# Expert rows written to token order inside the expert loop, in place of a gather by slot after it

### Which function is being tuned?

```python
logits = x_flat @ gate_w.T
scores = jax.nn.softmax(logits, axis=-1)
_, topk_ids = jax.lax.top_k(scores, NUM_EXPERTS_PER_TOK)        # 2 of 8
in_topk = jax.nn.one_hot(topk_ids, E, dtype=x.dtype).sum(axis=1)
w = scores * in_topk
gu = jnp.einsum('nh,eih->nei', x_flat, experts_gate_up)
g, u = (gu[..., :I], gu[..., I:])                               # I = 352
h = jax.nn.silu(g) * u
expert_out = jnp.einsum('nei,ehi->neh', h, experts_down)
out = jnp.einsum('neh,ne->nh', expert_out, w)
shared = jax.nn.silu(x_flat @ shared_gate_w.T) * (x_flat @ shared_up_w.T) @ shared_down_w.T
out = out + jax.nn.sigmoid(x_flat @ shared_expert_gate_w.T) * shared
```

### Which lines change?

The slot row grows from 256 to 260 numbers; number 256 carries the row's place in the output, choice * 2048 + token. Unused slots carry a number beyond row 4096. As a token's row goes out twice with two numbers, the scatter into the slots is done choice by choice: the first 16 DMAs have landed before the number is written anew and the other 16 start. In the loop GpSimd copies the 128 numbers of a tile out of the loaded rows, which from then on holds up the next load into that buffer, and writes the results with an indirect DMA to the rows they name. After the loop SyncE loads the rows in order, with 8 direct DMAs of 512 KB, two for each quarter of the tokens.

```diff
+DW = D + 4
-                pool.wait_ge(zeros_ready, 1)
+                nc.gpsimd.iota(sb.spare[:, :, :], pattern=[[P, SLOT_TILES], [0, DW - D]], base=2 * N,
+                               channel_multiplier=1).then_inc(zeros_ready, 1)
+                pool.wait_ge(zeros_ready, 2)
+                pool.dma_start(dram.xs.rearrange("(r p) d -> p r d", p=P)[:, :, D:DW],
+                               sb.spare[:, :, :].bitcast(F32)).then_inc(zeroed, 16)
...
-            def store(it, u):
-                sp.wait_ge(y_kept, it * 4 + (u + 1 + 2))
-                sp.dma_start(slot_tile(scr.ys, it, u), m.y[:, u, :]).then_inc(y_stored[u], 16)
-
             def body(it, first, last):
-                for u in range(4):
-                    if u < step_tiles(last):
-                        sp.wait_ge(x_turned, it * 4 + (u + 1))
-                        sp.dma_start(m.xg[:, u, :], slot_tile(scr.xs, it, u)).then_inc(xg_loaded[u], 16)
-                    if not first:
-                        store(it - 1, u)
-                for u in range(step_tiles(last) if last else 0):
-                    store(it, u)
+                for u in range(step_tiles(last)):
+                    sp.wait_ge(x_turned, it * 4 + (u + 1))
+                    sp.wait_ge(id_kept, it * 4 + (u + 1))
+                    sp.dma_start(m.xg[:, u, :], slot_tile(scr.xs, it, u)).then_inc(xg_loaded[u], 16)
             tiles(sp, body)
+            for u in range(4):
+                sp.wait_ge(y_stored[u], 16 * (ST // 4 - (0 if u < LAST_STEP else 1)))
+            for b in range(B):
+                for c in range(2):
+                    sp.dma_start(m.yg[c][:, QT * b:QT * (b + 1), 0:D],
+                                 scr.ys[c * N + b * S:c * N + (b + 1) * S, :].rearrange("(t p) d -> p t d", p=P)
+                                 ).then_inc(y_loaded[b], 16)
...
-            for t in range(TT):
-                for c in range(2):
+            for c in range(2):
+                if c == 1:
+                    pool.wait_ge(scattered, 16 * TT)
+                    nc.gpsimd.iota(sb.tok[:, :, D].bitcast(I32), pattern=[[P, TT]], base=N,
+                                   channel_multiplier=1).then_inc(rows_named, 1)
+                    pool.wait_ge(rows_named, 3)
+                for t in range(TT):
                     pool.indirect_dma_start(
                         out=scr.xs, out_offset=bass.IndirectOffsetOnAxis(ap=m.slot[:, c, t:t + 1], axis=0),
                         in_=sb.tok[:, t, :], in_offset=None).then_inc(scattered, 16)
-            for t in range(TT):
-                for c in range(2):
-                    pool.indirect_dma_start(
-                        out=m.yg[c][:, t, :], out_offset=None, in_=scr.ys[0:USED_TILES * P, :],
-                        in_offset=bass.IndirectOffsetOnAxis(ap=m.slot[:, c, t:t + 1], axis=0)
-                    ).then_inc(y_gathered[t // QT], 16)
+            def keep_id(it, u):
+                pool.wait_ge(xg_loaded[u], (it + 1) * 16)
+                if it:
+                    pool.wait_ge(y_stored[u], it * 16)
+                nc.gpsimd.tensor_copy(m.id[:, u:u + 1], m.xg[:, u, D:D + 1].bitcast(U32)).then_inc(id_kept, 1)
+
+            def scatter_y(it, u):
+                pool.wait_ge(id_kept, it * 4 + (u + 1 + 4))
+                pool.wait_ge(y_kept, it * 4 + (u + 1 + 2))
+                pool.indirect_dma_start(
+                    out=scr.ys, out_offset=bass.IndirectOffsetOnAxis(ap=m.id[:, u:u + 1], axis=0),
+                    in_=m.y[:, u, :], in_offset=None).then_inc(y_stored[u], 16)
+
+            def body(it, first, last):
+                for u in range(step_tiles(last)):
+                    keep_id(it, u)
+                    if u:
+                        scatter_y(it, u - 1)
+                    elif not first:
+                        scatter_y(it - 1, 3)
+                if last:
+                    scatter_y(it, LAST_STEP - 1)
...
-                dve.wait_ge(y_gathered[b], 16 * 2 * QT)
+                dve.wait_ge(y_loaded[b], 16 * 2)
...
             def keep_y(it, u):
                 dve.wait_ge(down_done, it * 4 + (u + 1 + 2))
-                dve.wait_ge(y_stored[u], (it + 1) * 16)
+                dve.wait_ge(id_kept, it * 4 + (u + 1 + 4))
...
-        sb.tok = buf("tok", [P, TT, D], F32)
+        sb.tok = buf("tok", [P, TT, DW], F32)
-        scratch.xs = dram("slots_in", [SLOT_TILES * P, D], F32)
-        scratch.ys = dram("slots_out", [SLOT_TILES * P, D], F32)
+        scratch.xs = dram("slots_in", [SLOT_TILES * P, DW], F32)
+        scratch.ys = dram("slots_out", [2 * N + SLOT_TILES * P, D], F32)
```

More of the change, by code:

```diff
@@ L321, in normalise @@
                 for t in range(QT * b, QT * b + QT):
-                    nc.vector.tensor_scalar(sb.tok[:, t, :], sb.x[:, t, :], sb.mv[:, t, 0:1], sb.rstd[:, t:t + 1],
+                    nc.vector.tensor_scalar(sb.tok[:, t, 0:D], sb.x[:, t, :], sb.mv[:, t, 0:1], sb.rstd[:, t:t + 1],
                                             ALU.subtract, ALU.mult).then_inc(norm_done, 1)
@@ L558, in normalise @@
                 dve.wait_ge(sums_ready, hg * B + b + 1)
-                dst = sb.tok[:, b * QT:(b + 1) * QT, :].rearrange("p t (g f) -> p g t f", g=GROUPS)
+                dst = sb.tok[:, b * QT:(b + 1) * QT, 0:D].rearrange("p t (g f) -> p g t f", g=GROUPS)
                 nc.vector.tensor_tensor(
@@ L658, in body @@
                     pool.dma_start(dram.xs.rearrange("(g r p) d -> g p r d", g=GROUPS, p=P)[
-                        bass.ds(hg, 1), :, :, :].rearrange("g p r d -> (g p) r d"),
+                        bass.ds(hg, 1), :, :, 0:D].rearrange("g p r d -> (g p) r d"),
                         sb.zeros[:, :].unsqueeze(1).to_broadcast([P, SLOT_TILES // GROUPS, D])).then_inc(zeroed, 16)
@@ L850, in normalise @@
                     k = B * g + b
-                    nc.vector.tensor_scalar(tile_of(sb.tok, g)[:, b, :], tile_of(sb.x, g)[:, b, :], sb.mv[:, k, 0:1],
+                    nc.vector.tensor_scalar(tile_of(sb.tok, g)[:, b, 0:D], tile_of(sb.x, g)[:, b, :], sb.mv[:, k, 0:1],
                                             sb.rstd[:, k:k + 1], ALU.subtract, ALU.mult).then_inc(norm_done, 1)
@@ L967, in _ @@
                     pool.wait_ge(hid_added, 2 * (v - 1))
-                nc.gpsimd.tensor_scalar(hs, sb.tok[:, 2 * v:2 * v + 2, :], f.gate, None, ALU.mult).then_inc(f.scaled, 1)
+                nc.gpsimd.tensor_scalar(hs, sb.tok[:, 2 * v:2 * v + 2, 0:D], f.gate, None, ALU.mult).then_inc(f.scaled, 1)
                 pool.wait_ge(f.scaled, v + 1)
@@ L1025, in mixture_phase @@
     y_stored = [sem(f"y_stored{i}") for i in range(4)]
-    y_gathered = [sem(f"y_gathered{b}") for b in range(B)]
+    y_loaded = [sem(f"y_loaded{b}") for b in range(B)]
+    id_kept, rows_named = sem("id_kept"), sem("rows_named")
     y_added = sem("y_added")
@@ L1054, in _ @@
         def _(sp):
-            for u in range(4):
-                sp.nop().then_inc(y_stored[u], 16)
             for e in range(E):
@@ L1068, in slot_tile @@
                     bass.ds(it, 1), u, :, :].rearrange("i p d -> (i p) d")
-            def store(it, u):
-                sp.wait_ge(y_kept, it * 4 + (u + 1 + 2))
-                sp.dma_start(slot_tile(scr.ys, it, u), m.y[:, u, :]).then_inc(y_stored[u], 16)
             def body(it, first, last):
-                for u in range(4):
-                    if u < step_tiles(last):
-                        sp.wait_ge(x_turned, it * 4 + (u + 1))
-                        sp.dma_start(m.xg[:, u, :], slot_tile(scr.xs, it, u)).then_inc(xg_loaded[u], 16)
-                    if not first:
-                        store(it - 1, u)
-                for u in range(step_tiles(last) if last else 0):
-                    store(it, u)
-            tiles(sp, body)
+                for u in range(step_tiles(last)):
+                    sp.wait_ge(x_turned, it * 4 + (u + 1))
+                    sp.wait_ge(id_kept, it * 4 + (u + 1))
+                    sp.dma_start(m.xg[:, u, :], slot_tile(scr.xs, it, u)).then_inc(xg_loaded[u], 16)
+            tiles(sp, body)
+            for u in range(4):
[5 more added lines that the diff above has]
+                                 ).then_inc(y_loaded[b], 16)
             for b in range(B):
@@ L1107, in _ @@
             pool.nop().then_inc(x_turned, 4)
-            pool.wait_ge(zeroed, 16 * (H // HG))
-            pool.wait_ge(slots_ready, 1)
-            for t in range(TT):
-                for c in range(2):
+            pool.nop().then_inc(id_kept, 4)
+            nc.gpsimd.memset(sb.tok[:, :, D:DW], 0.0).then_inc(rows_named, 1)
+            pool.wait_ge(rows_named, 1)
+            nc.gpsimd.iota(sb.tok[:, :, D].bitcast(I32), pattern=[[P, TT]], base=0,
+                           channel_multiplier=1).then_inc(rows_named, 1)
+            pool.wait_ge(rows_named, 2)
+            pool.wait_ge(zeroed, 16 * (H // HG + 1))
+            pool.wait_ge(slots_ready, 1)
+            for c in range(2):
+                if c == 1:
```

(23 more changed lines are left out.)

### Where does the old version spend its time?

How to read it: one execution, slowest core, us unless ns; L and a number is a source line. 1 busy time by engine, 2 the same in 40 slices (tenths; PEclk the granted TensorE clock), 3 DMA queues, 4 the chain that set the end, 5 groups by cost and what they waited for, 6 DMA issues and landing times. The chain is left out here.

```text
span 1059.9 us, 21384 instructions
## 1 busy us (share of the span) xinstructions
PE 969.8 (91%) x7727; PEld 554.2 (52%) x7728; DVE 577.3 (54%) x1698; ACT 481.8 (45%) x660; POOL 563.7 (53%) x566
## 2 busy tenths in 40 slices
PE   6989999999978989899999999989949999999926
PEld 3644444444464445544444444775526777777514
DVE  4867888888471127778888888344402222222125
ACT  2437777778641103377777787431101222322100
POOL 3468999999628302599999999400560000000640
PEclk9979999999988998989999999969969999999967
DMA  8573837382002513562424341218230112211322
GB/s 294 201 202 59 217 57 217 60 218 49 16 22 93 170 49 99 166 142 57 107 58 107 59 106 27 84 34 293 72 107 6 60 59 67 62 59 50 89 74 80
DMA packets 87571, 107.33 MB, mean 101 GB/s; under 512 B 10032, under 2 KB 69816, under 8 KB 87480
## 3 DMA queue, kind: packets, MB, share of 16 engines
q1 hardware_dynamic: 77208, 85.91, 29.9%
q0 software_dynamic: 4416, 13.64, 3.9%
q10 hardware_dynamic: 5856, 6.56, 1.9%
HBM read 76.84 MB, written 29.23 MB: 100 GB/s over the span
## 5 line engine op out<-in xcount | busy, mean ns | idle before, releaser
L604 ACT ACTIVATE pT<-ps 128x1024 f32<-128x1024 f32 x256 | 248.3, 1023 | 94.1 <-PE ps L476 93.9
L642 POOL TENSOR_TENSOR xT<-nmax,xT 128x512 f32<-128x512 f32 x192 | 195.7, 1042 | 20.1 <-DVE nmax L544 19.8
L642 POOL TENSOR_TENSOR s<-nmax,s 128x512 f32<-128x512 f32 x192 | 196.5, 1041 | 15.9 <-DVE nmax L544 11.8
L544 DVE CUSTOM_DVE_ANT_0 xT<-ps,bias 128x512 f32<-128x512 f32 x256 | 166.5, 688 | 41.8 <-PE ps L463 37.4
L544 DVE CUSTOM_DVE_ANT_0 s<-ps,bias 128x512 f32<-128x512 f32 x256 | 166.0, 688 | 40.7 <-PE ps L463 39.4
L463 PE MATMUL ps<-ks,qs 97*128 97x512 bf16 (+1 forms) x512 | 162.3, 397 | 7.9 <-DVE nmax L544 3.2
L491 PE MATMUL ps<-pT,vq 128*32 128x512 f32 x1024 | 135.8, 607 | 2.4
L1120 POOL DMA_INDIRECT tok<-slots_out,slot x16 | 15.2, 950 | 199.3 <-DMA slots_out<-y 194.8
L1138 PE MATMUL ps<-xT,sgu 128*128 128x512 f32 (+1 forms) x192 | 89.7, 625 | 24.8 <-DVE h L1391 24.0
L1187 PE MATMUL ps<-gu,xgT 128*128 x312 | 98.8, 460 | 0.7 <-ACT xgT L1270 0.7
L463 PEld LDWEIGHTS ps<-ks,qs 97*128 97x128 bf16 (+1 forms) x512 | 30.7, 98 | 127.4 <-DVE nmax L544 65.2
(11 more groups left out here) (159 smaller groups left out, 1220.9 us busy)
## 6 DMA issues: line engine op xcount, KB each, us to landing
bias<-in_bias SPq DMA_DIRECT2D x16, 1024.0 KB, 6.5
qk_scratch<-parts SPq DMA_DIRECT2D x64, 128.0 KB
qs<-qk_scratch SPq DMA_DIRECT2D x32, 192.0 KB, 3.4
ks<-qk_scratch SPq DMA_DIRECT2D x32, 192.0 KB, 4.0
gu<-in_gate_up SPq DMA_DIRECT2D x8, 704.0 KB, 9.6
slots_in<-zeros POOLq DMA_DIRECT2D x4, 1280.0 KB, 6.5
xg<-slots_in SPq DMA_DIRECT2D x39, 128.0 KB, 2.0
slots_out<-y SPq DMA_DIRECT2D x39, 128.0 KB
```

Source lines behind the costliest of these rows:

```text
L544: nc.vector.tensor_tensor_reduce(at.s[m % 4][:, qt, :], sb.ps[:, ring_bank(tile_place[u - 1 + hg * 64]), :], at.bias[:, j if per_head_bias ...
L604: nc.scalar.activation(at.pT[:, slot(m // HG, m % HG), 2 * half:2 * half + 2, :], sb.ps[:, 2 + 2 * half:4 + 2 * half, :], ACT.Exp).then_in ...
L642: nc.gpsimd.tensor_tensor(s, at.nmax[:, m % 4, qt:qt + 1].to_broadcast([P, S]), s, ALU.subtract).then_inc(pool_less_max, 1)
```

### How long did it take before?

| what | value |
|---|---|
| time, median of 3 | 1062.46 us |
| time of the profiled execution | 1061.62 us |
| its span | 1059.9 us |
| busy: TensorE (PE), VectorE (DVE), ScalarE (ACT), GpSimd (POOL) | 91%, 54%, 45%, 53% |
| expert loop on TensorE, last down product begins | 979.30 us |
| GpSimd: wait ahead of its first gather | 194.8 us, for `slots_out` |
| chain of waits from 1020 us on | DVE L1410 29.5%, another core or an unknown queue 23.2%, PE L1138 14.7%, PE L1152 13.0% |
| DMA packets, megabytes | 87571, 107.33 |

### What was predicted before the run?

The prediction took the kernel to wait for its gather after the loop, and TensorE with it. It summed 1062.5 - 25.6 + 1 = about 1038 us, 8 times in 10 between 1030 and 1049.

### Did it help?

Run time went down by 2.8%.

| | before | after |
|---|---|---|
| time, median | 1062.41 us (10 runs, 1060.07 to 1066.74) | 1032.79 us (9 runs, 1030.92 to 1035.61) |
| ratio, 95% interval | | 0.9716 (0.9698 to 0.9734) |
| profiled execution: time, span | 1061.62 us, 1059.9 us | 1031.49 us, 1029.4 us |

The account below looks back on a forecast made before the run.

Parts of the forecast that it names:

- 25.6 us from the part after the loop: After the loop: without the wait for the gather, TensorE's three late blocks run through, 23.2 + 2.4 = 25.6 us less.
- nothing from the loop: Expert loop: GpSimd's copy and indirect DMA fit into a tile's 4.22 us, so no change of pace.
- 1 us lost before it: Scatter before the loop: drain and iota add an estimated 3 us; 1 us counted lost, several us of doubt both ways.
- the wait that the prediction blamed: After the loop: the kernel, and TensorE with it, waits for the gather; TensorE stands idle for 23.21 us.
- what TensorE and VectorE waited for: After the loop: VectorE's experts' sums, ordered ahead of late products, wait for the gather until 1028.87 us; TensorE idles 23.21 us.
- a drain might break it up: Scatter before the loop: the unnamed wait, 9.67 us ahead of a product, could be broken up by the drain and get shorter.
- The loads in order cost nothing: After the loop: loads need 4 MB, each quarter wanted only some 20 us after the last tile; nothing counted.
- The end behind TensorE's last product: End of the kernel: VectorE's sums and the last store stay as they are.

### Why was the prediction right, and where its reason was wrong?

I predicted 1038 us (1030 to 1049), with 25.6 us from the part after the loop, nothing from the loop, and 1 us lost before it. Measured were 1032.79 us; the direction and the range held. That they held is in part luck: the change removes the gather, and with it the wait that the prediction blamed and also the hold that really cost the time, so the idle time that was read from the trace went away for another reason than the one given.

**The main cause.** The kernel before issues 32 indirect DMAs from GpSimd in one unbroken train after the loop, 1.25 us apart, and such a train holds the other engines (keeps instructions from starting although nothing that they read is missing) from some 16 to 19 us after its start until about 5 us after its last instruction. TensorE lost 23.2 us to this, of which VectorE's catching up fills about the last 7.1, and 2.2 us more in the 8 products behind it, which ran at a granted clock of 0.50 from 1036.7 to 1041.1 us, the lower of the two levels (1.2 GHz), and took 5.90 us; in the kernel after, with 0.64 us of idle time ahead of them, the clock stayed at 1.00 and they took 3.67. The change spreads the indirect DMAs over the loop, one for each tile of 4.22 us, and loads in order through SyncE. With the loads alone put into the kernel before (in place of the gather, so that the rows it adds are not those of the tokens), the time fell from 1067.4 to 1042.6 us, by 24.8 us, just what the stage lost between the two profiled executions (79.2 to 54.4 us).

**The step that failed: what TensorE and VectorE waited for.** The prediction said that after the loop the kernel waits for its gather, and that VectorE's order, which puts the experts' sums first, passes that wait on to TensorE. The size of the idle time was read rightly and its cause was not. The sums that came at 1007.85, 1019.08 and 1028.87 us read only the shared expert's products, and ScalarE, which reads no gathered row either, stood for 26.93 us with no named releaser, where it stands for 8.03 us in the kernel after. With the experts' sums moved behind everything else, so that no row was needed early, the hold stayed and the time rose by 0.35%. VectorE's order only added to the loss: with the sums moved, the 8 products behind TensorE's idle time came 5.7 us earlier, counted from the end of the loop. With a pause of about 2 us after each 8 gathers, which delivers the rows later, TensorE's 23.2 us shrank to 1.1, and the time fell by 17.6 us. The data dependence that the prediction named is worth only some 7 us, and only once the hold is gone: with the pauses the part after the loop took 61.4 us in place of 54.4 with loads in order, and VectorE waited 6.51 us of that for gathered rows.

**The term that was mis-sized: the scatter before the loop.** The prediction noted a wait there "for something that the rows do not name", allowed that a drain might break it up, and counted 1 us lost. The stage from the first scatter to the loop became 4.9 us shorter. A wait in the middle of its 32 scatters until the first 16 have landed, as the change has it between the two choices, put alone into the kernel before made it 0.73% faster (0.25% either way). The change did not heal this stage: its two trains of 16 last some 20 us each, and ScalarE still stood 14.30 and 9.23 us in it with no named releaser, where the longest of its waits in a run without a hold is 8.0 us. With pauses after each 8 indirect DMAs, in the scatter and in the gather, and no other edit, the kernel before took 1027.35 us in place of 1067.83, 3.7% less, where the whole change brought 2.8%. The length of this stage also varies between kernels whose scatter is the same, 64.3 us in the trace of before and 71.0 to 71.1 in four others, so the 4.9 us of a single pair of profiled executions are an indication of the size and no more.

**What was right.** The loop keeps its pace of 4.22 us and its 167.5 us; GpSimd's copy and indirect store of 0.98 us fit into it, and the store into the four buffers gave no new wait. The loads in order cost nothing, as their last issue is at 984.67 us and the first sum that needs them comes at 1001.38 us. The end behind TensorE's last product did not change. The sum is -24.8 after the loop, -4.9 before it, and -0.8 up to the first scatter, a difference in stages that the change hardly touches: -30.5 us between the profiled spans of 1059.9 and 1029.4 us.

**What the hold is.** That an unbroken train of 32 indirect DMAs causes it, and that waiting for the landing of each 8 prevents it, is shown. Through what, is not. The Trainium skill, page "SBUF — State Buffer", section "Who interferes with whom", says that GpSimd and VectorE can lock each other out of a shared port pair, and that "PE and ACT never wait on anyone". By that rule a port lock could hold VectorE but not ScalarE; ScalarE's wait grew from 8.03 to 26.93 us, so the port lock alone does not explain it. The same skill, page "Runtime: NRT & Kernel Launch", section "Instruction fetch mechanics", says that each engine's sequencer fetches its instructions through a DMA queue of its own. Engines that run on for 16 to 19 us and then starve would fit that. The trace of before speaks both ways: from 1003 to 1029 us it shows packets of GpSimd's queue alone, and that hold ended at 1028.87 us without a packet of an instruction queue (the next comes at 1039 us); but where the hold in the scatter ended, at 793.9 us, an instruction packet stands at 793.7 us. It has only two instruction queues, with 58 and 34 packets in all, so it neither shows such a fetch waiting nor rules it out.

### What carries over to other kernels?

Ask of an idle time whether the instruction behind it needs what you blame: "remote" in front of instructions that read nothing of the gather was the clue here, in two engines at once. Where GpSimd issues 16 or more indirect DMAs in a row, look for it, and let GpSimd wait for the landing of each 8 (numbers between 8 and 16 were not tried); six such waits were worth more here than the rewrite of the data path. Direct loads or plain DMAs, where the order of the rows allows them, did not bring the hold in any run, the plain ones from GpSimd in a train of 17 us only.

### What did the runs show of the hardware that I had not expected?

- A train of indirect DMAs of 128 rows of 1 KB, issued 1.25 us apart by GpSimd, held VectorE, ScalarE and in two of the traces TensorE's issue (single products 2 to 3 us apart). Trains of 8, about 10 us long, with a wait for their landing between them, left no idle time without a named releaser; of two trains of 16, about 20 us long, the first held the others from some 16 to 19 us on and the second, begun when the first had landed, already within its first 7 us; trains of 32 did until about 5 us after their last instruction (789.2 to 793.9 us, 1023.8 to 1028.9 us).
- The DMA traffic was not what lacked: from 1008 to 1024 us, in the hold, GpSimd's queue moved 1.70 MB, 107 GB/s, which is 13 gathers of 128 KB, the number issued in that time.
- An indirect DMA of 128 KB occupied GpSimd for 0.95 to 0.98 us and recurred each 1.25 to 1.27 us; a plain one of the same size took 0.54 us and recurred each 0.53 us.
